# A shared expert's gate and up columns cut into three blocks instead of four, with an earlier normalization

### What is the reference?

```python
logits = x @ router_w.T                      # 64 experts
probs = softmax(logits)
topk_w, topk_ids = top_k(probs, 8)
topk_w = topk_w / sum(topk_w)
gu = x @ ws_gate_up                          # shared expert, 256 -> 2 * 192
sg, su = gu[:, :192], gu[:, 192:]
shared = silu(sg) * su @ ws_down             # 192 -> 256
return routed + shared                       # routed: 64 experts, capacity 128 each
```

### What was edited?

The shared expert's 192 gate columns and 192 up columns are laid out in three blocks of 128 columns: gate 0 to 127, up 0 to 127, and a third that holds gate 128 to 191 beside up 128 to 191. The third is one product into one PSUM bank; the activation reads its gate part on partitions 0 to 63 and its up part on partitions 64 to 127. The down projection contracts over 128 and 64 rows instead of 96 and 96. The weights come in by six transfers instead of two. On ScalarE the normalization moves from behind the copies of the counts to ahead of the exponents, with its wait for the store of the rows. The wait of the transposes' copies is on the third block's product.

```diff
--- before.py
+++ after.py
@@ -1098,7 +1098,8 @@
             return sems[-1]
 
         RW, RT = sb("router_rows", [E, D]), sb("router_T", [P, KC, E])
-        GU, DN = sb("shared_gu", [P, KC, 2 * F]), sb("shared_dn", [FH, 2, D])
+        FR = F - P
+        GU, DN = sb("shared_gu", [P, KC, 3, P]), sb("shared_dn", [P, 2, D])
         rows, hT = sb("rows", [P, 2, GT, ROW]), sb("hT", [P, 2, KC, GN])
         neg, m8, e8 = sb("neg", [P, GT]), sb("m8", [P, GT, TOPK]), sb("e8", [P, GT, TOPK])
         ex, rep, mask = sb("ex", [P, GT, E]), sb("rep", [P, GT, E]), sb("mask", [P, GT, E], BF16)
@@ -1106,7 +1107,7 @@
         cnt, tot = sb("cnt", [E, 2, GT, P], BF16), sb("tot", [E, TILES])
         cum, start = sb("cum", [E, TILES]), sb("start", [E, TILES])
         wsum, carrier = sb("wsum", [P, GT]), sb("carrier", [P, 1])
-        th, act_in = sb("th", [FH, 2, GN]), sb("act_in", [FH, 2, GN])
+        th, act_in = sb("th", [P, 2, GN]), sb("act_in", [P, 2, GN])
         zero, onesE = sb("zero", [P, ROW]), sb("onesE", [E, TILES])
         tp = [c.enter_context(nc.psum_tensor(f"rt_tp{k}", [P, GN], F32)) for k in range(KC)]
         lg = c.enter_context(nc.psum_tensor("rt_lg", [P, GT, P], F32))
@@ -1123,8 +1124,13 @@
         @block.sync
         def _(sp):
             sp.dma_start(RW[:], router_w).then_inc(q["w_in"], 16)
-            sp.dma_start(GU[:], ws_gate_up.rearrange("(k p) f -> p k f", p=P)).then_inc(q["w_in"], 16)
-            sp.dma_start(DN[:], ws_down.rearrange("(k p) f -> p k f", p=FH)).then_inc(q["w_in"], 16)
+            gate_up = ws_gate_up.rearrange("(k p) f -> p k f", p=P)
+            for a in range(2):
+                sp.dma_start(GU[:, :, a], gate_up[:, :, a * F:a * F + P]).then_inc(q["w_in"], 16)
+                sp.dma_start(GU[:, :, 2, a * FR:(a + 1) * FR], gate_up[:, :, a * F + P:(a + 1) * F]
+                             ).then_inc(q["w_in"], 16)
+            sp.dma_start(DN[:, 0], ws_down[0:P, :]).then_inc(q["w_in"], 16)
+            sp.dma_start(DN[0:FR, 1], ws_down[P:F, :]).then_inc(q["w_in"], 16)
             sp.wait_ge(q["consts"], 2)
             sp.dma_start(rows_dram[NT:NT + P, :], zero[:]).then_inc(q["tail_sem"], 16)
             sp.dma_start(out[NT:NT + P, :], zero[:, 0:D]).then_inc(q["tail_sem"], 16)
@@ -1172,7 +1178,7 @@
 
         @block.tensor
         def _(pe):
-            pe.wait_ge(q["w_in"], 49)
+            pe.wait_ge(q["w_in"], 7 * 16 + 1)
             for k in range(KC):
                 last = pe.transpose(tp[k][:, 0:E], RW[:, k * P:(k + 1) * P], m["ident"][0:E, 0:E])
             last.then_inc(q["rt0"], 1)
@@ -1199,20 +1205,23 @@
                                          start=k == 0, stop=k == KC - 1)
                 last.then_inc(q["lg_ready"], 1)
 
-            def gate_up(g, s, f):
-
-                pe.wait_ge(q["t_done"], g * 2 + f + 1)
+            def gate_up(g, s):
+
+                pe.wait_ge(q["a_done"], g * 2 + 1)
                 for j in range(KC):
-                    last = pe.matmul(gu[0][0:FH, :], GU[:, j, f * FH:(f + 1) * FH], hT[:, s, j, :],
-                                     start=j == 0, stop=j == KC - 1)
+                    last = pe.matmul(gu[0][:], GU[:, j, 0], hT[:, s, j, :], start=j == 0, stop=j == KC - 1)
                 last.then_inc(q["gate_ready"], 1)
-                pe.wait_ge(q["a_done"], g * 2 + f + 1)
-                if f == 0:
-                    pe.wait_ge(q["x_done"], g * GT + 1)
+                pe.wait_ge(q["x_done"], g * GT + 1)
                 for j in range(KC):
-                    last = pe.matmul(gu[1][0:FH, :], GU[:, j, F + f * FH:F + (f + 1) * FH], hT[:, s, j, :],
-                                     start=j == 0, stop=j == KC - 1)
+                    last = pe.matmul(gu[1][:], GU[:, j, 1], hT[:, s, j, :], start=j == 0, stop=j == KC - 1)
                 last.then_inc(q["up_ready"], 1)
+
+            def rest(g, s):
+
+                pe.wait_ge(q["t_done"], g * 2 + 2)
+                for j in range(KC):
+                    last = pe.matmul(gu[0][:], GU[:, j, 2], hT[:, s, j, :], start=j == 0, stop=j == KC - 1)
+                last.then_inc(q["gate_ready"], 1)
 
             def counts(g):
                 pe.wait_ge(q["mask_ready"], g + 1 + 1)
@@ -1229,18 +1238,19 @@
                     if r >= 2:
                         pe.wait_ge(q["x_done"], g * GT + (r - 1) + 1)
                     for f in range(2):
-                        last = pe.matmul(gu[2 - r % 2][:, 0:D], act_in[:, f, r * P:(r + 1) * P], DN[:, f, :],
+                        n = FR if f else P
+                        last = pe.matmul(gu[2 - r % 2][:, 0:D], act_in[0:n, f, r * P:(r + 1) * P], DN[0:n, f, :],
                                          start=f == 0, stop=f == 1)
                     last.then_inc(q["dn_ready"], 1)
 
             def two_groups(b, last=False):
                 for s in range(2):
                     g = b * 2 + s
-                    gate_up(g, s, 0)
+                    gate_up(g, s)
                     if not (last and s == 1):
                         logits(g + 1, 1 - s)
                     counts(g)
-                    gate_up(g, s, 1)
+                    rest(g, s)
                     if not last:
                         transposes(g + 2, s)
                     down(g)
@@ -1275,7 +1285,7 @@
                 act.wait_ge(q["tp_ready"], g + 1 + 1)
 
                 if later(g, 2):
-                    act.wait_ge(q["up_ready"], g * 2 - 1)
+                    act.wait_ge(q["gate_ready"], g * 2 - 1)
                 for k in range(KC):
                     act.copy(hT[:, s, k, :], tp[k][:]).then_inc(q["hT_ready"], 1)
 
@@ -1289,12 +1299,16 @@
                 act.wait_ge(q["gate_ready"], g * 2 + (f + 1) + 1)
 
                 act.wait_ge(q["t_done"], g * 2 + 1)
-                act.activation(th[:, f, :], gu[0][0:FH, :], ACT.Tanh, scale=0.5).then_inc(q["th_ready"], 1)
+                n = FR if f else P
+                act.activation(th[0:n, f, :], gu[0][0:n, :], ACT.Tanh, scale=0.5).then_inc(q["th_ready"], 1)
 
             def two_groups(b, last=False):
                 for s in range(2):
                     g = b * 2 + s
                     tanh(g, 0)
+                    if not last:
+                        act.wait_ge(rows_out[s], b * 16 + 16 + 1)
+                        normalize(b + 1, s)
                     if not (last and s == 1):
                         exponents(g + 1)
                     act.wait_ge(q["cp_ready"], g + 1 + 1)
@@ -1303,10 +1317,6 @@
                              cp[:].rearrange("e a (r t) -> e a r t", r=2)[:, :, :, P]).then_inc(q["topk"], 1)
                     act.copy(cnt[:, s].rearrange("e (a r) t -> e a r t", r=2),
                              cp[:].rearrange("e a (r t) -> e a r t", r=2)[:, :, :, 0:P]).then_inc(q["cnt_ready"], 1)
-                    if not last:
-
-                        act.wait_ge(rows_out[s], b * 16 + 16 + 1)
-                        normalize(b + 1, s)
                     tanh(g, 1)
                     if not last:
                         copy_hT(g + 2, s)
@@ -1362,13 +1372,16 @@
 
             def swish(g, f):
 
+                n = FR if f else P
                 v.wait_ge(q["th_ready"], g * 2 + (f + 1) + 1)
-                v.scalar_tensor_tensor(th[:, f, :], th[:, f, :], 1.0, gu[0][0:FH, :], ALU.add, ALU.mult
+                v.scalar_tensor_tensor(th[0:n, f, :], th[0:n, f, :], 1.0, gu[0][0:n, :], ALU.add, ALU.mult
                                        ).then_inc(q["t_done"], 1)
                 v.wait_ge(q["t_done"], g * 2 + (f + 1) + 1)
-                v.wait_ge(q["up_ready"], g * 2 + (f + 1) + 1)
+                if f == 0:
+                    v.wait_ge(q["up_ready"], g + 1 + 1)
                 v.wait_ge(q["dn_ready"], g * GT + 1)
-                v.scalar_tensor_tensor(act_in[:, f, :], th[:, f, :], 0.5, gu[1][0:FH, :], ALU.mult, ALU.mult
+                v.scalar_tensor_tensor(act_in[0:n, f, :], th[0:n, f, :], 0.5,
+                                       gu[0][FR:2 * FR, :] if f else gu[1][:], ALU.mult, ALU.mult
                                        ).then_inc(q["a_done"], 1)
 
             def two_groups(b, last=False):
```

### What did one profiled run look like?

The page is one execution under the profiler, slowest core; times in us unless marked ns, Lnnn a source line. Parts: engine busy times, 40 slices in busy tenths (PEclk is TensorE's granted clock), DMA queues, the critical chain, the costliest instruction groups (busy, mean ns, idle before and its releaser), DMA issues. The chain is left out here.

```text
span 2302.2 us, 39618 instructions
## 1 busy us (share of the span) xinstructions
PE 1827.9 (79%) x11264; PEld 1441.7 (63%) x11264; DVE 1687.5 (73%) x4120; ACT 854.6 (37%) x2355; POOL 1337.8 (58%) x1094
## 2 busy tenths in 40 slices
PE   3569989889889888888888897774689886677775
PEld 1357767767768677676677776663555554566664
DVE  3479998988989989989989999983544543545452
ACT  1234544544544544534444433225032321122221
POOL 0278778768678778777786787757000000455554
PEclk9789999999999999999999999997889998788888
DMA  6502122122120311311221211007352222577774
GB/s 198 139 19 74 38 74 74 38 66 64 48 75 23 89 57 38 92 57 38 83 58 35 74 28 46 10 1 226 99 145 78 77 75 72 129 171 176 171 177 80
DMA packets 281824, 190.69 MB, mean 83 GB/s; under 512 B 177712, under 2 KB 273072, under 8 KB 279600
## 3 DMA queue, kind: packets, MB, share of 16 engines
q1 hardware_dynamic: 262080, 162.33, 24.4%
q0 software_dynamic: 12288, 18.88, 4.8%
q10 hardware_dynamic: 7280, 7.34, 1.0%
HBM read 117.97 MB, written 70.55 MB: 82 GB/s over the span
## 5 line engine op out<-in xcount | busy, mean ns | idle before, releaser
L602 PE MATMUL sc_S<-sc_outer,ident 128*128 128x128 f32 x4096 | 590.0, 290 | 212.4 <-DVE sc_outer L928 174.2
L602 PEld LDWEIGHTS sc_S<-sc_outer,ident 128*128 128x128 f32 x4096 | 506.3, 195 | 361.2 <-issue 185.9
L827 POOL TENSOR_TENSOR sc_sqp<-sc_Sc,sc_lanes 128x1024 f32<-128x1024 f32 x256 | 518.2, 2024 | 141.6 <-ACT sc_Sc L513 138.0
L906 DVE TENSOR_REDUCE sc_DU<-sc_prod 128x32 f32<-128x544 f32 x512 | 370.8, 724 | 39.7 <-DVE sc_prod L894 37.2
L894 DVE TENSOR_TENSOR sc_prod<-sc_S,sc_lanes 128x512 f32<-128x512 f32 x512 | 351.2, 686 | 52.6 <-PE sc_S L602 31.0
L928 DVE TENSOR_TENSOR sc_outer<-sc_DU,sc_lanes 128x512 f32<-128x512 f32 x512 | 353.1, 690 | 17.1
L513 ACT COPY sc_Sc<-sc_S 128x128 f32<-128x128 f32 x512 | 191.6, 387 | 393.5 <-DVE sc_prod L894 393.1
L809 POOL TENSOR_TENSOR sc_uq<-sc_U,sc_KQ 128x256 f32<-128x256 f32 x256 | 196.9, 769 | 163.4 <-ACT sc_U L462 163.4
L609 PE MATMUL sc_OT<-ident,sc_sqp 128*128 128x128 f32 x2048 | 276.5, 280 | 0.0
L609 PEld LDWEIGHTS sc_OT<-ident,sc_sqp 128*128 128x128 f32 x2048 | 243.7, 146 | 0.0
L656 PE MATMUL sc_pj<-pj_W,pj_nT 128*128 128x512 f32 x448 | 237.5, 613 | 0.0
(11 more groups left out here) (171 smaller groups left out, 2836.2 us busy)
## 6 DMA issues: line engine op xcount, KB each, us to landing
sc_lanes<-lanes_dram SPq DMA_DIRECT2D x16, 2048.0 KB, 8.0
lanes_dram<-sc_stage SPq DMA_DIRECT2D x112, 256.0 KB, 4.1
wgu<-in_L_ffn_w_gate_dram SPq DMA_DIRECT2D x64, 192.0 KB, 3.0
wgu<-in_L_ffn_w_up_dram SPq DMA_DIRECT2D x64, 192.0 KB, 3.5
wd<-in_L_ffn_w_down_dram SPq DMA_DIRECT2D x64, 192.0 KB, 3.7
rows_dram<-rt_rows SPq DMA_DIRECT2D x16, 640.0 KB, 3.4
scan_dram<-sc_ow SPq DMA_DIRECT2D x16, 512.0 KB, 4.3
x_again<-in_L_attn_x_dram SPq DMA_DIRECT2D x8, 1024.0 KB, 12.0
```

Source lines behind the costliest of these rows:

```text
L602: last = pe.matmul(S[h][:, 0:HI * HD].rearrange("p (i j) -> p i j", j=HD), m["ident"][:], outer[:, h, :, t, :], start=False, stop=t == MB ...
L827: pool.tensor_tensor(sqp[:, g, :, r].rearrange("p j (t i) -> p j t i", i=HD), Sc[:, b % RS].rearrange("p j (o i) -> p j o i", o=1) .broadc ...
L906: v.tensor_reduce(diff[b % 2][:, h], prod[:, b % 2, half[h]], AX.X, ALU.add, negate=True).then_inc(step[h], 1)
```

### How fast was the old version?

| what | value |
|---|---|
| median of three runs | 2292.44 us |
| the profiled execution's own time | 2304.29 us |
| its span | 2302.2 us |
| TensorE busy over the span | 1827.9 us (79%) |
| VectorE busy | 1687.5 us (73%) |
| ScalarE busy | 854.6 us (37%) |
| granted TensorE clock, whole span | 0.936 |
| granted clock, 1700 to 1940 us, by 20 us | 0.83 to 1.00 |
| TensorE busy in each 20 us of the same stretch | 15.03 to 18.13 us |
| VectorE busy in each 20 us of the same stretch | 7.48 to 11.76 us |

### What was expected?

The prediction took a loop through three engines to bound the routing stage. Clock loss 17, start 5 and weight loads 2, less 2 in the last group, gave +22, with overlap +18 us: 2310 us, range 2290 to 2328.

### Did it help?

The kernel now needs 4.9% more time.

| | before | after |
|---|---|---|
| median | 2293.45 us (4 runs, 2290.63 to 2301.27) | 2409.48 us (4 runs, 2409.16 to 2413.4) |
| ratio | | 1.0489, 95% interval 1.0464 to 1.0513 |
| span of the profiled execution | 2302.2 us | 2407.0 us |
| granted clock, whole span | 0.936 | 0.901 |
| TensorE busy | 1827.9 us | 1901.3 us |

There are 64 passes fewer, and TensorE is busy 73 us longer. Nearly all of the loss lies in the routing stage: its last add comes 107 us later, and the time from there to the end of the span is 359 us before and 356 us after. Of the 107 us, 2.6 us lie ahead of the stage: its first weight transfer is issued at 1656.28 us before and at 1658.86 us after.

A forecast was written before the change was run, and what follows sets the result against it.

The forecast's parts named there:

- the group's loop: Routing stage: down projection, first gate and up block, logits, top-k, second activation bound each group, repeating in 15.94 us.
- the passes taken out: Second gate and up block, off the loop: four of sixteen passes, about 1.8 us per group, turn into idle time.
- one gap of about 3.7 us: TensorE ahead of the down projection: idle time becomes one gap (0.58 + 1.38 + 1.8).
- the longer gap: Ahead of the down projection: most groups start it at low clock, 1.1 us more per group, +17 us.
- a down projection takes 3.77 us at 2.4 GHz and 7.07 us at 1.2 GHz: Down projection, on the loop: the two durations used to price lost clock; today one group in three loses 1.6 to 3.3 us.
- The sum: Whole change: 17 + 5 + 2 - 2 = +22 us, less some overlap, +18 us.
- the start: Stage start: normalizing behind the rows' store costs +2 us first group, +3 us second; four more weight loads +2 us.
- normalizing earlier only spares the transposes a wait: Routing groups: transposes start without their 0.58 us wait; nothing on the loop gets shorter, except in the last group.
- the 18 us of the forecast: Whole kernel: net slowdown after some overlap, predicted time 2310 us; slower given 0.70.

### Why was the prediction wrong?

The main cause of the measured outcome is the shape of the down projection's products. Their sixteen passes now turn between 128 and 64 rows, two by two, where all had 96 rows. With only that undone in the changed kernel (128 rows throughout, zeros in the rows without data) the time fell from 2409.48 to 2321.03 us, so it accounts for about 88 of the 116 us. With such a mix brought into the kernel before and nothing else (96 and 64 rows, which leaves out 32 of the 192 columns), the time rose from 2300.21 to 2385.73 us.

It works in two ways. First, a turn costs time: TensorE loads no weights of the other shape until about the end of the passes before. A down projection took 5.02 us with turns against 3.60 us without at full clock, and 9.2 us against 6.9 us at the low one. Second, such passes do not bring the clock back from 1.2 to 2.4 GHz. With 128 rows throughout and the same idle gap of 3.78 us ahead, the clock was up again inside the down projection (5.41 us in all; granted clock 0.50 from 1753 to 1755 us, 1.00 from 1756 us). With the mix it stayed down through the down projection, the gate passes and part of the up passes behind it (9.16, 3.78 and 2.45 us; granted clock 0.50 from 1789 to 1801 us). A group took 23.50 us on average with the mix and 17.79 us with 128 rows throughout. Of these 5.7 us the turns at the low clock are 2.3 us (9.2 less 6.9), and the longer stretch at the low clock is the other 3.4 us; this division is an estimate. The Trainium skill, "TensorEngine Tiling (Array Packing)", Key Properties, says that a change of the tiling mode drains TensorE, and its section Available Configurations lists tiles of 128 and of 64 rows as different modes. The trace fits this, with weight loads in pairs of one shape and 0.33 us without a load between them at full clock, 0.65 us at the low one, and no such gap where all passes have one shape; that a product over 64 rows switches the mode is an inference, as the trace does not name the mode.

Point by point:

- That the group's loop (down projection, first gate and up block, logits, top-k, second activation) bounds the stage, and that the passes taken out were off it: right. The second activation still starts 0.23 us behind top-k, the stretch from the logits to the down projection stayed at 8.8 us, and the removed passes turned into idle time.
- That the idle time would come together in one gap of about 3.7 us: right, it is 3.78 us.
- That the longer gap lowers the clock for most down projections, an estimate of 1.1 us more per group, 17 us in all: right in kind. It is seen where the rows are uniform: every down projection starts at the low clock, and the mean period is 17.79 us against 16.89 us, 0.9 us more. But the 1.8 us of removed passes are not what it took: with the earlier normalization alone, four blocks kept and a gap of 2.1 us, the mean period was already 17.97 us.
- That a down projection takes 3.77 us at 2.4 GHz and 7.07 us at 1.2 GHz after the change as before it: this is the step that failed. The sum took over durations of passes that all have 96 rows for passes that turn between 128 and 64. They took 9.16 us, and the gate and up block behind them lost 2.4 us more. The mean period rose by 6.6 us (16.89 to 23.50 us) where the forecast had 1.1 us. The number of passes was counted; the change from 96 to 128 and 64 rows was given no price.
- That the start costs 2 us for the weights, 2 us in the first group and 3 us in the second, 7 us in all: too much. The first down projection does come 6.4 us later (1688.02 and 1694.40 us), but 2.6 us of that lie ahead of the stage's first weight transfer. From that transfer to the first transpose it is 5.0 us before and 5.6 us after, so the six transfers cost 0.6 us. From the first transpose to the first down projection it is 3.2 us more. The wait for the store of the rows fell on the first group alone (6.93 us), and the second, which waited 3.40 us before, no longer does.
- That in the steady groups normalizing earlier only spares the transposes a wait: too kind. Alone it cost 0.7%, 2319.69 us against 2303.21 us: with a gap in one piece of 2.1 us or more all fifteen down projections ran partly at the low clock, where with 0.58 and 1.3 us and the transposes between it was six of fifteen.

With 128 rows throughout, the change costs 0.94%, about 21 us against the 2300.21 us of the kernel before beside it. That is near the 18 us of the forecast, in part by luck: the earlier normalization alone, taken as harmless in the steady groups, brings 16 us. Open stays how the clock's part divides between the turns and the 64 rows. In the kernel before, 64 rows in both halves, with no turns inside the down projection, cost 37 us (2340.64 us) with the clock low in two groups of three. No run had turns without passes over 64 rows, so whether the turns alone would keep the clock down was not tried, and neither were 64 rows without turns in the changed kernel.

### What carries over to other kernels?

Count a product's shapes and not only its passes: splitting 192 rows into 128 and 64 needs as many passes as 96 and 96, and where the two alternate it was behind 88 of the 116 us that this kernel lost; padding the short half with zeros won them back. Passes taken off TensorE off the path that bounds the loop gave nothing here, and the idle time that they leave can be charged to the next passes at half the clock; look at what the gap touches before joining two short gaps into one. Timing such a change by the low and the full clock of the old passes holds only while the shape stays.

### What did the hardware show?

- Turning between 128 and 64 rows cost about 0.18 us a turn at 2.4 GHz (1.42 us for eight) and 0.3 us at 1.2 GHz (a pair of passes takes 1.15 us, and sixteen passes of one shape 6.9 us, which is 0.86 us a pair).
- Passes over 64 rows ran as fast as those over 96 at full clock (3.75 and 3.77 us for sixteen), but after sixteen of them in a row, 6.38 us with all but about the first 0.9 us at 1.2 GHz, the next gate passes were still slow (3.73 us). Zeros in the unused rows gave another course: sixteen passes of 128 rows, half of them with zeros in rows 64 to 127, were back at full clock before their end (5.41 us in most groups, 6.7 us at most).
- After a single idle gap of 2.1 us the clock fell in every steady group (the third to the fourteenth) of one kernel (the kernel before with the earlier normalization), and in nine of twelve of another (the changed kernel with 128 rows throughout and the third block computed twice).
